# Attention scores by key: where a step's values stand behind the scores, and the row halves that the scores of a step use

## The chip, the cores and the metric

The kernel runs on one core of a Trainium2 chip. Time is device microseconds of one launch. Three runs of the kernel before gave 861.79, 864.0 and 866.49 us (median 864.0). The profiled execution, from which every duration below comes, is a run of its own: 860.52 us.

## The reference

A block of three layers on x of 2 x 1024 tokens by 512: half a feed-forward layer with low-rank adapters, a causal attention layer, and the feed-forward layer again, each behind a layer norm and added to x.

```python
x = x + 0.5 * _L0_ffn_ref(_layernorm(x), ...)
x = x + _L0_attn_ref(_layernorm(x), ...)     # 32 heads of 16, causal softmax, output projection
x = x + 0.5 * _L0_ffn_ref(_layernorm(x), ...)
```

Inside the attention: scores = q kT / 4, those above the diagonal are left out, softmax over the keys, then times v.

## The kernel before, in words

Stage A (norm, first feed-forward, projections to q, k, v in scratch memory) and stage C (output projection, second feed-forward) are not touched. Stage B is the attention: 16 **units** of one batch element and four heads each. The four heads lie as two row halves e = 0, 1 (rows 0 to 63 and 64 to 127 of the packed q and k, the contraction side of TensorE) times two pairs r = 0, 1.

A unit does two things at once.

- **Scores by query** ("tops", `top_scores` L1151, and `diagonal_scores` L1161 and L1166): for the *next* unit, TensorE makes scores of queries by keys in PSUM, in two places of two banks each; VectorE takes the row maxima (`b_top`, L1090, L1095, L1102). They come in 20 jobs, `RING`: a turn, LOW (2), MID (2), two diagonal jobs, FULL (2), a second turn, FULL (6), HIGH (2), two diagonal jobs. After each of the two blocks VectorE joins the maxima (`join`, L1109), TensorE turns them (L1208), VectorE negates them into two parts (L1114, L1116) and the SP queue copies them into rows of the packed q. The turn of one block opens the next unit; the other stands in the middle.
- **Scores by key** (`exp_scores`, L1180): for this unit, TensorE makes the scores of a step of 128 keys, with the negated maximum as two more contraction rows; ScalarE takes exp into `b_probs` (L1050); on diagonal steps GpSimd masks (L1035); then `values` (L1196) multiplies by v and adds up in one PSUM bank. A unit has 12 **steps** s = 0 to 11 and `NE` = 40 score jobs j ("score j" below): four of one pair each, 512 or 384 queries wide, in steps 0, 1 and 4 to 9; two of both pairs, of 256 or 128 queries, in steps 2, 3, 10 and 11. "V4" below is the values of step 4.

Scores by key go through three PSUM banks: score j waits until ScalarE has read score j - 3 (`s_taken`). `b_probs` has three buffers, so ScalarE's first exp of step s waits for the values of step s - 3. `values` waits for the last exp of its step or, on diagonal steps (0 to 3, 8 to 11), for GpSimd's second mask of it. ScalarE takes the sums out of the PSUM bank (`take_out`, L1057) behind j = 4 and j = 16; values of steps 0 and 4, which start a new sum, wait for it.

TensorE executes its queue in program order. The order is written out: 20 **rounds** k = 0 to 19 (`ROUNDS`), called R0 to R19 below. A round issues scores 2k and 2k + 1 beside the ring job that `BESIDE` gives it (`round_of`), or alone (R17, R19 and the whole last unit, `both_banks`); `VALUES` tells which step's values follow a round. In a round with LOW, MID, FULL or HIGH of half e the scores by key are of half 1 - e, interleaved with the tops. So parities of a four-job step are 1, 1, 0, 0, and the values of step 4 stand behind R9, that is behind the fourth score of step 5.

Of the kernel before, what the change touches and what calls it, by code (L numbers as in the profile page):

```python
# [50 lines left out]
PAIRS = HG // 2  # L51
# [820 lines left out]
EXPS = []  # L872
for _s, (_c, _kt) in enumerate(STEPS):
    if _kt < CT * _c + 2:
        EXPS += [(_s, e, (r,)) for e in (1, 0) for r in range(PAIRS)]
    else:
        EXPS += [(_s, e, (0, 1)) for e in (0, 1)]
NE = len(EXPS)
EXP_BANKS = 3
assert NE % EXP_BANKS == 1 and NPACK == EXP_BANKS and NS % PBUF == 0  # L880
LAST_EXP = [max(j for j, job in enumerate(EXPS) if job[0] == s) for s in range(NS)]
ROUNDS = NE // 2


BESIDE = {0: 1, 1: 2, 2: 3, 3: 4, 4: 5, 5: 6, 6: 7, 7: 8, 8: 10, 9: 11, 10: 12, 11: 13, 12: 14, 13: 15, 14: 16, 15: 17,
          16: 18, 18: 19}
AFTER = {7: 9}
VALUES = {0: 10, 1: 11, 3: 0, 5: 1, 6: 2, 7: 3, 9: 4, 11: 5, 13: 6, 15: 7, 17: 8, 19: 9}
assert sorted([0] + list(BESIDE.values()) + list(AFTER.values())) == list(range(NR))


def step_width(s):
    c, kt = STEPS[s]
    return CH - max(0, kt - CT * c) * P


def stage_b(nc, ps, ident, masks, q_scr, k_scr, v_scr, o_scr, pack0, loaded0, woT, x1_scr, start_c, scale):
# [3 lines left out]
    with ExitStack() as ctx:  # L901
# [52 lines left out]
        def ring_at(u, n):  # L954
            return u * NR + (NF + n)

        def place_of(n):
            return n % PLACES
# [4 lines left out]
        def exp_bank(r, j):  # L963
            return EXP_BANK + (r + j) % EXP_BANKS
# [179 lines left out]
        def _(pe):  # L1144
            def rows_of(e, n):
                return slice(e * HALF, e * HALF + n)
# [24 lines left out]
            def exp_scores(u, r, j, n):  # L1171

                s, e, pairs = EXPS[j]
                c, kt = STEPS[s]
                w = step_width(s)
                if n == 0:
                    if j == 0 or j == LAST_EXP[CT - 1] + 1:
                        pe.wait_ge(*neg_in[c][u])
                    pe.wait_ge(*s_taken[u * NE + j - EXP_BANKS])
                mm = pe.matmul(ps[:, exp_bank(r, j), n * w:(n + 1) * w],  # L1180
                               k_pack[r][rows_of(e, SROWS), pairs[n], kt * P:(kt + 1) * P],
                               q_pack[r][rows_of(e, SROWS), c, pairs[n], CH - w:CH], start=True, stop=True)
                if n == len(pairs) - 1:
                    mm.then_inc(s_made.sem, 1)

            def values(u, r, s):
                c, kt = STEPS[s]
                skip = CH - step_width(s)
                if s in DIAG:
                    pe.wait_ge(*masked[(u * len(DIAG) + DIAG.index(s)) * 2 + 1])  # L1190
                else:
                    pe.wait_ge(*s_taken[u * NE + LAST_EXP[s]])
                if kt == 0:
                    pe.wait_ge(*o_taken[2 * u + c - 1])
                for h in range(HG):
                    mm = pe.matmul(ps[32 * h:32 * h + VC, O_BANK, skip:CH], v_pack[r][:, kt, h * VC:(h + 1) * VC],  # L1196
                                   probs[:, s % PBUF, h % 2, h // 2, 0:CH - skip], start=(kt == 0),
                                   stop=(kt == CT * (c + 1) - 1))
                mm.then_inc(pv_made.sem, 1)

            def place_free(n):
                pe.wait_ge(*place_taken[n - PLACES])

            def turn(job, n, place, u):
                c = job[1]
                place_free(n)
                pe.wait_ge(*peak_ok[c][u + (1 - c)])
                pe.transpose(ps[0:HG * CT, 2 * place, 0:P], peak[:, c, :], ident[:, :]).then_inc(place_made.sem, 1)  # L1208

            def both_banks(u, r, k):  # L1210

                a, b = 2 * k, 2 * k + 1
                for n in range(len(EXPS[a][2])):
                    exp_scores(u, r, a, n)
                    exp_scores(u, r, b, n)

            def round_of(u, r, k, n):
                job, place, pack = RING[n], place_of(n), (r + 1) % NPACK
                if job[0] == "diag":
                    if EXPS[2 * k][1] == EXPS[2 * k + 1][1]:  # L1220
                        exp_scores(u, r, 2 * k, 0)
                        place_free(ring_at(u, n))
                        diagonal_scores(job[1], job[2], place, pack)
                        exp_scores(u, r, 2 * k + 1, 0)
                    else:
                        both_banks(u, r, k)
                        place_free(ring_at(u, n))
                        diagonal_scores(job[1], job[2], place, pack)
                    return
                _, e, parts = job  # L1230
                assert EXPS[2 * k][1] == EXPS[2 * k + 1][1] == 1 - e
                widths = [part[3] for part in parts]
                place_free(ring_at(u, n))
                top_scores(e, 0, parts[0], 0, place, pack)
                exp_scores(u, r, 2 * k, 0)
                if len(parts) == 2:
                    top_scores(e, 0, parts[1], widths[0], place, pack)
                mm = top_scores(e, 1, parts[0], 0, place, pack)
                if len(parts) == 1:
                    mm.then_inc(place_made.sem, 1)  # L1240
                exp_scores(u, r, 2 * k + 1, 0)
                if len(parts) == 2:
                    top_scores(e, 1, parts[1], widths[0], place, pack).then_inc(place_made.sem, 1)

            def unit(u, r, i, first, last):
                nr, ni = (r + 1) % NPACK, i + (r + 1) // NPACK
                if not last:
                    pe.wait_ge(*loaded[nr][ni])
                turn(RING[0], ring_at(u, 0), place_of(0), u)
                for k in range(ROUNDS):  # L1250
                    if k in BESIDE and not last:
                        round_of(u, r, k, BESIDE[k])
                    else:
                        both_banks(u, r, k)
                    if k in AFTER and not last:
                        turn(RING[AFTER[k]], ring_at(u, AFTER[k]), place_of(AFTER[k]), u)
                    if k in VALUES:
                        s = VALUES[k]
                        if k > 1:
                            values(u, r, s)  # L1260
                        elif not first:
                            values(u - 1, (r + 2) % NPACK, s)

            pe.wait_ge(*loaded[0][0])
            for n, job in enumerate(FIRST):
# [7 lines left out]
                else:  # L1273
                    _, e, parts = job
# [6 lines left out]
            pe.wait_ge(*ones_in[0])  # L1281
            pe.wait_ge(*o_clear[0])
            over_units(pe, unit)
            values(UNITS - 1, (UNITS - 1) % NPACK, NS - 2)
            values(UNITS - 1, (UNITS - 1) % NPACK, NS - 1)
# [275 lines left out]
```

## Time and profile before

| what | value |
|---|---|
| median of three runs | 864.0 us (861.79 to 866.49) |
| profiled execution | 860.52 us |
| its span, first to last instruction | 858.8 us |
| around the span | 1.7 us |
| granted TensorE clock, mean | 0.947 |
| TensorE matmul busy | 775.9 us, 90% |
| VectorE busy | 583.1 us, 68% |
| ScalarE busy | 419.1 us, 49% |

A busy share is a mean over stages that have different limits, and a matmul counts as busy while it waits in the array's pipeline, so 90% does not say that TensorE is the limit. Stage B lies between about 256 and 735 us of the span. Its unit is read from the repeating rows of the join: the unit's length is the distance between two of them.

### The profile page before, as it was taken

Reading aid. Unit: us, or ns where it says so; the run is one execution under the profiler, and the core shown is the slowest. Engines: PE = TensorE matmul, PEld = TensorE weight load, DVE = VectorE, ACT = ScalarE, POOL = GpSimd, SP = SyncE. Lnnn points to the kernel's source line nnn. Section 1 sums busy time; section 2 is a strip of 40 time slices with the busy share of each in tenths; the row PEclk is TensorE's granted clock in tenths of the full one; section 3 lists DMA queues with packets and bytes.
Section 4 is the critical chain, followed back from the end, with each engine's and each line's share of the span. In section 5 each row is a group of like instructions: output and inputs, shape, how many; then the busy total and the mean of one; then the engine's idle time right before and its main releaser. Section 6 shows DMA issues by size and latency. Waiting matters only on the chain. (4 is left out here: it accounts for less than half of the span.)

```text
span 858.8 us, 17594 instructions
## 1 busy us (share of the span) xinstructions
PE 775.9 (90%) x5356; PEld 490.8 (57%) x5356; DVE 583.1 (68%) x810; ACT 419.1 (49%) x846; POOL 233.3 (27%) x436
## 2 busy tenths in 40 slices
PE   4598999999958899999999999999999999699997
PEld 2477888888845444445444444444544442488886
DVE  4275637566328788888889888888888840556764
ACT  2423223132110577776777777777777775221121
POOL 3242324332200121122211221122211220446441
PEclk9889999999985799999999999999999995699999
DMA  9726336261596625764477545774467027167711
GB/s 283 222 86 182 116 103 207 97 180 68 139 256 81 79 47 74 102 84 68 67 86 101 72 65 65 100 92 63 70 79 102 10 70 159 56 135 171 176 68 49
DMA packets 80338, 92.97 MB, mean 108 GB/s; under 512 B 42812, under 2 KB 44348, under 8 KB 79980
## 3 DMA queue, kind: packets, MB, share of 16 engines
q1 hardware_dynamic: 80300, 92.48, 53.3%
q8 instruction: 21, 0.34, 0.2%
q14 instruction: 17, 0.14, 0.1%
HBM read 56.96 MB, written 34.87 MB: 107 GB/s over the span
## 5 line engine op out<-in xcount | busy, mean ns | idle before, releaser
L1050 ACT ACTIVATE b_probs<-ps 128x512 f32<-128x512 f32 (+2 forms) x640 | 312.5, 558 | 159.0 <-PE ps L1180 153.7
L1102 DVE TENSOR_REDUCE b_top<-ps 128x2 f32<-128x1024 f32 (+2 forms) x256 | 232.5, 954 | 25.9 <-PE ps L1151 25.2
L1035 POOL TENSOR_SCALAR_AFFINE_SELECT b_probs<-b_probs 128x256 f32<-128x256 f32 x256 | 101.2, 406 | 373.9 <-ACT b_probs L1050 371.2
L1180 PE MATMUL ps<-b_q_pack,b_k_pack 50*128 50x512 f32 (+1 forms) x480 | 137.4, 401 | 0.1
L1151 PE MATMUL ps<-b_k_pack,b_q_pack 48*128 48x512 f32 (+3 forms) x400 | 100.2, 370 | 9.7 <-DVE b_top L1102 9.7
L1090 DVE TENSOR_REDUCE b_top<-ps 128x8 f32<-128x1024 f32 x64 | 77.1, 1223 | 39.6 <-PE ps L1166 39.6
L1196 PE MATMUL ps<-b_probs,b_v_pack 128*17 128x512 f32 (+1 forms) x960 | 101.4, 494 | 0.2
L1151 PEld LDWEIGHTS ps<-b_k_pack,b_q_pack 48*128 48x128 f32 x400 | 60.7, 191 | 64.5 <-DVE b_top L1102 46.5
L1180 PE MATMUL ps<-early_q_pack,early_k_pack 50*128 50x512 f32 (+3 forms) x288 | 86.6, 428 | 2.9 <-ACT b_probs L1050 2.6
L1180 PEld LDWEIGHTS ps<-b_q_pack,b_k_pack 50*128 50x128 f32 x480 | 66.2, 185 | 39.0 <-ACT b_probs L1050 37.8
L1151 PE MATMUL ps<-early_k_pack,early_q_pack 48*128 48x512 f32 (+3 forms) x240 | 64.0, 396 | 18.4 <-PEq L271 9.9
L1151 PEld LDWEIGHTS ps<-early_k_pack,early_q_pack 48*128 48x128 f32 x240 | 38.7, 206 | 50.8 <-DVE b_top L1102 30.2
L1196 PE MATMUL ps<-b_probs,early_v_pack 128*17 128x512 f32 (+3 forms) x576 | 66.4, 539 | 0.3
L1180 PEld LDWEIGHTS ps<-early_q_pack,early_k_pack 50*128 50x128 f32 x288 | 41.7, 199 | 38.7 <-ACT b_probs L1050 28.5
L548 ACT ACTIVATE a_parts<-ps,a_b_qk 128x512 fp32r<-128x512 f32 x32 | 22.0, 688 | 76.9 <-PE ps L92 63.5
L499 ACT ACTIVATE a_x_t<-ps 128x512 fp32r<-128x512 f32 x31 | 17.8, 598 | 64.8 <-PE ps L734 64.8
L1370 ACT ACTIVATE c_x_t<-ps 128x512 fp32r<-128x512 f32 x16 | 9.6, 599 | 65.5 <-PE ps L1490 65.5
L451 POOL TENSOR_TENSOR a_var_eps<-a_moments,small 128x1 f32<-128x1 f32 x32 | 8.2, 255 | 118.1 <-DVE a_moments L590 118.1
L1161 PE MATMUL ps<-hide,pick 64*128 64x512 bf16 (+1 forms) x256 | 39.1, 341 | 0.4 <-DVE b_top L1102 0.3
L626 DVE TENSOR_TENSOR a_v_tile<-ps,a_biases 128x512 f32<-128x512 f32 x16 | 11.0, 690 | 41.6 <-DMA v_scr<-a_v_tile 36.4
L1095 DVE TENSOR_REDUCE b_top<-ps 128x4 f32<-128x1024 f32 x32 | 37.7, 1218 | 0.2
L92 PE MATMUL ps<-a_x_t,a_w_q_hi 128*128 128x512 f32 x128 | 32.6, 390 | 2.5 <-DVE a_v_tile L626 2.5
(130 smaller groups left out, 1199.0 us busy)
## 6 DMA issues: line engine op xcount, KB each, us to landing
q_scr<-a_parts SPq DMA_DIRECT2D x16, 512.0 KB, 3.9
k_scr<-a_parts SPq DMA_DIRECT2D x16, 512.0 KB, 2.8
b_q_pack<-q_scr SPq DMA_DIRECT2D x60, 128.0 KB, 5.5
b_k_pack<-k_scr SPq DMA_DIRECT2D x60, 128.0 KB, 5.8
early_q_pack<-q_scr SPq DMA_DIRECT2D x36, 128.0 KB, 5.7
early_k_pack<-k_scr SPq DMA_DIRECT2D x36, 128.0 KB, 6.2
v_scr<-a_v_tile SPq DMA_DIRECT2D x16, 272.0 KB, 4.7
a_x_in<-x SPq DMA_DIRECT2D x16, 256.0 KB, 2.6
```

The costliest lines, as they stand in the source:

```text
L92: last = pe.matmul(psum, left(a, ic), right(b, ic), start=(n == 0 and ic == 0), stop=(done is not None and n == len(terms) - 1 and ic == N ...
L499: act.activation(x_t[0][:, :, at:at + P], ps[:, 2 + n % 2, :].rearrange("p (c n) -> p c n", c=NI), ACT.Copy).then_inc(t_hi.sem, 1)
L548: act.activation(parts[:, j % QKBUF, 0, :], ps[:, 4 + j % 4, :], ACT.Identity, bias=b_qk[:, kq, j % NI:j % NI + 1]).then_inc(qk_hi.sem, 1)
L1035: pool.affine_select(out=diagonal, in_=diagonal, compare_op=ALU.is_ge, fill=0.0, base=0, pattern=[[0, PAIRS], [1, P]], channel_multiplier= ...
L1050: act.activation(probs[:, s % PBUF, e, pairs[0]:pairs[-1] + 1, 0:w], ps[:, exp_bank(r, j), 0:len(pairs) * w].rearrange("p (r n) -> p r n", ...
L1090: dve.tensor_reduce(dst, banks.rearrange("p e (q n) -> p e q n", n=P), AX.X, ALU.max).then_inc(place_taken.sem, 1)
L1095: dve.tensor_reduce(dst, banks.rearrange("p r (c n) -> p r c n", c=2), AX.X, ALU.max).then_inc(place_taken.sem, 1)
L1102: last = dve.tensor_reduce(kinds(kind, 1, 1)[:, e, :, 0, q], banks[:, :, at:at + w], AX.X, ALU.max)
L1151: return pe.matmul(ps[:, 2 * place + r, at:at + w], q_pack[pack][rows_of(e, KROWS), c, r, q * P:(q + 1) * P], k_pack[pack][rows_of(e, KROW ...
L1161: pe.matmul(to, pick[rows_of(e, HALF), (half + e) % 2, :], above.unsqueeze(1).to_broadcast([HALF, CT, P - a]), start=half == 0, stop=False)
L1180: mm = pe.matmul(ps[:, exp_bank(r, j), n * w:(n + 1) * w], k_pack[r][rows_of(e, SROWS), pairs[n], kt * P:(kt + 1) * P], q_pack[r][rows_of( ...
L1196: mm = pe.matmul(ps[32 * h:32 * h + VC, O_BANK, skip:CH], v_pack[r][:, kt, h * VC:(h + 1) * VC], probs[:, s % PBUF, h % 2, h // 2, 0:CH - ...
```

## The change

The list of scores now begins a step with one score of half 0, then two of half 1, then one of half 0 (parities 0, 1, 1, 0). Score 0 is issued alone, in front of R0; a round k issues scores 2k + 1 and 2k + 2, so that both are still of the half that its ring job doesn't use; there are 19 rounds, and score 39 is issued alone behind the last. From step 4 on, the values of a step stand one round earlier, behind the third score of the next step.

```diff
-        EXPS += [(_s, e, (r,)) for e in (1, 0) for r in range(PAIRS)]
+        EXPS += [(_s, 0, (0,)), (_s, 1, (0,)), (_s, 1, (1,)), (_s, 0, (1,))]
...
-ROUNDS = NE // 2
+ROUNDS = NE // 2 - 1
...
-VALUES = {0: 10, 1: 11, 3: 0, 5: 1, 6: 2, 7: 3, 9: 4, 11: 5, 13: 6, 15: 7, 17: 8, 19: 9}
+VALUES = {0: 10, 1: 11, 3: 0, 5: 1, 6: 2, 7: 3, 8: 4, 10: 5, 12: 6, 14: 7, 16: 8, 18: 9}
...
             def both_banks(u, r, k):
-                a, b = 2 * k, 2 * k + 1
+                a, b = 2 * k + 1, 2 * k + 2
                 for n in range(len(EXPS[a][2])):
                     exp_scores(u, r, a, n)
-                    exp_scores(u, r, b, n)
+                    if len(EXPS[a][2]) == len(EXPS[b][2]):
+                        exp_scores(u, r, b, n)
+                if len(EXPS[a][2]) != len(EXPS[b][2]):
+                    for n in range(len(EXPS[b][2])):
+                        exp_scores(u, r, b, n)
...
                 top_scores(e, 0, parts[0], 0, place, pack)
-                exp_scores(u, r, 2 * k, 0)
+                for m in range(len(EXPS[a][2])):
+                    exp_scores(u, r, a, m)
...
                 turn(RING[0], ring_at(u, 0), place_of(0), u)
+                for m in range(len(EXPS[0][2])):
+                    exp_scores(u, r, 0, m)
                 for k in range(ROUNDS):
...
                             values(u - 1, (r + 2) % NPACK, s)
+                for m in range(len(EXPS[NE - 1][2])):
+                    exp_scores(u, r, NE - 1, m)
```

TensorE's order at the start of a unit (unit 0): the turn, then R0 with the LOW job of half 0. L1208 and L1210 are the turn, L1151 and L1153 tops, L1180 and L1182 scores by key. Before:

```order
L1208 MATMUL ps<-ident,b_peak 16x128
L1151 MATMUL ps<-b_k_pack,b_q_pack 128x384
L1180 MATMUL ps<-early_q_pack,early_k_pack 128x512
L1151 MATMUL ps<-b_k_pack,b_q_pack 128x128
L1151 MATMUL ps<-b_k_pack,b_q_pack 128x384
```

and now:

```order
L1210 MATMUL ps<-ident,b_peak 16x128
L1182 MATMUL ps<-early_q_pack,early_k_pack 128x512
L1153 MATMUL ps<-b_k_pack,b_q_pack 128x384
L1182 MATMUL ps<-early_q_pack,early_k_pack 128x512
L1153 MATMUL ps<-b_k_pack,b_q_pack 128x128
L1153 MATMUL ps<-b_k_pack,b_q_pack 128x384
```

Score 0 moved from between R0's tops to a place in front of all of them.

TensorE's order at the end of a unit (unit 0), from the first diagonal job of the second block (L1161 and L1166, now L1163 and L1168) to the last values of the unit (L1196, now L1198). Before, from R16:

```order
L1180 MATMUL ps<-early_q_pack,early_k_pack 128x384
L1161 MATMUL ps<-hide,pick 128x512 x2
L1161 MATMUL ps<-hide,pick 128x4x64 x2
L1166 MATMUL ps<-b_k_pack,b_q_pack 128x128 x8
L1180 MATMUL ps<-early_q_pack,early_k_pack 128x384 x3
L1196 MATMUL ps<-b_probs,early_v_pack 17x512 x4
L1180 MATMUL ps<-early_q_pack,early_k_pack 128x256 x4
L1161 MATMUL ps<-hide,pick 128x512 x2
```

and now, from the second half of R16:

```order
L1182 MATMUL ps<-early_q_pack,early_k_pack 128x384
L1198 MATMUL ps<-b_probs,early_v_pack 17x512 x4
L1182 MATMUL ps<-early_q_pack,early_k_pack 128x384
L1182 MATMUL ps<-early_q_pack,early_k_pack 128x256 x3
L1182 MATMUL ps<-early_q_pack,early_k_pack 128x128
L1182 MATMUL ps<-early_q_pack,early_k_pack 128x256
L1182 MATMUL ps<-early_q_pack,early_k_pack 128x128
L1163 MATMUL ps<-hide,pick 128x512 x2
```

Between V8 and the second diagonal job stood four score matmuls (scores 36 and 37); now seven stand there (scores 35 to 38, of which 38 waits for ScalarE to have read 35).

## Rows read from the trace of the kernel before

**Rows 1.** Page, part 1: busy us, share of the span, instructions of each engine.

```profile
PE 775.9 (90%) x5356; PEld 490.8 (57%) x5356; DVE 583.1 (68%) x810; ACT 419.1 (49%) x846; POOL 233.3 (27%) x436
```

**Rows 2.** Windows: stretch, length, busy of PE, PEld, DVE, ACT, POOL, clock, DMA share, GB/s.

```profile
500.00:600.00 100.00, 93.77 (x872) 47.17 (x868) 83.01 (x104) 72.74 (x153) 24.43 (x62) 1.00 0.57 76
641.60:670.60 29.00, 27.34 (x234) 13.40 (x234) 23.11 (x29) 20.43 (x42) 6.31 (x17) 0.94 0.55 76
710.00:720.00 10.00, 9.28 (x33) 2.04 (x32) 0.20 (x1) 5.70 (x12) 0.00 (x0) 0.52 0.76 173
```

**Rows 3.** Timeline of VectorE: start, length, instruction; the join that opens a unit.

```profile
504.27 0.21 DVE L1109 TENSOR_REDUCE b_peak<-b_top 128x16 f32<-128x48 f32 x1
531.74 0.21 DVE L1109 TENSOR_REDUCE b_peak<-b_top 128x16 f32<-128x48 f32 x1
698.40 0.21 DVE L1109 TENSOR_REDUCE b_peak<-b_top 128x16 f32<-128x48 f32 x1
```

**Rows 4.** Timeline, start of one unit: turn, R0, first maxima.

```profile
504.63 0.27 PE L1208 MATMUL ps<-ident,b_peak 128*16 128x128 f32 x1 [0.51 <-DVE b_peak L1109]
504.82 0.44 PE L1151 MATMUL ps<-early_k_pack,early_q_pack 48*128 48x384 f32 x1
504.94 0.49 PE L1180 MATMUL ps<-b_q_pack,b_k_pack 50*128 50x512 f32 x1
504.95 0.18 PEld L1151 LDWEIGHTS ps<-early_k_pack,early_q_pack 48*128 48x128 f32 x1
505.74 0.96 DVE L1102 TENSOR_REDUCE b_top<-ps 128x2 f32<-128x768 f32 x1 [0.22 <-PE ps L1151]
```

**Rows 5.** Timeline of the last unit: two scores of one half back to back.

```profile
698.95 0.72 PE L1180 MATMUL ps<-early_q_pack,early_k_pack 50*128 50x512 f32 x2
```

**Rows 6.** Timeline of the same unit: diagonal maxima, R6 and the values behind it.

```profile
511.25 2.35 DVE L1090 TENSOR_REDUCE b_top<-ps 128x8 f32<-128x1024 f32 x2 [0.72 <-PE ps L1166]
...
513.02 0.18 PEld L1151 LDWEIGHTS ps<-early_k_pack,early_q_pack 48*128 48x128 f32 x1 [0.64 <-DVE b_top L1090]
...
513.69 0.63 PE L1196 MATMUL ps<-b_probs,b_v_pack 128*17 128x256 f32 x8
```

**Rows 7.** Timeline of the same unit: R8, take-out, V4, then R12 to R14.

```profile
516.29 0.18 PEld L1151 LDWEIGHTS ps<-early_k_pack,early_q_pack 48*128 48x128 f32 x1 [0.88 <-DVE b_top L1102]
...
517.40 0.59 ACT L1057 ACTIVATE b_o_t<-ps 128x512 f32<-128x512 f32 x1
...
518.04 0.13 PEld L1196 LDWEIGHTS ps<-b_probs,b_v_pack 128*17 128x17 f32 x8 [0.30 <-ACT b_o_t L1057]
...
521.63 0.18 PEld L1151 LDWEIGHTS ps<-early_k_pack,early_q_pack 48*128 48x128 f32 x1 [0.85 <-DVE b_top L1102]
...
522.17 2.06 ACT L1050 ACTIVATE b_probs<-ps 128x512 f32<-128x512 f32 x4 [0.54 <-PE ps L1180]
...
522.82 0.18 PEld L1180 LDWEIGHTS ps<-b_q_pack,b_k_pack 50*128 50x128 f32 x1 [0.32 <-ACT b_probs L1050]
...
523.25 0.13 PEld L1196 LDWEIGHTS ps<-b_probs,b_v_pack 128*17 128x17 f32 x8 [0.24 <-ACT b_probs L1050]
...
524.23 0.18 PEld L1151 LDWEIGHTS ps<-early_k_pack,early_q_pack 48*128 48x128 f32 x1 [0.85 <-DVE b_top L1102]
```

**Rows 8.** Timeline of the same unit's end: R16, V8, R18, last diagonal maxima.

```profile
526.82 0.18 PEld L1180 LDWEIGHTS ps<-b_q_pack,b_k_pack 50*128 50x128 f32 x1 [0.85 <-ACT b_probs L1050]
...
527.30 0.49 ACT L1050 ACTIVATE b_probs<-ps 128x384 f32<-128x384 f32 x1 [0.47 <-PE ps L1180]
...
528.21 0.13 PEld L1196 LDWEIGHTS ps<-b_probs,b_v_pack 128*17 128x17 f32 x8 [0.19 <-issue]
...
529.20 0.30 PEld L1180 LDWEIGHTS ps<-b_q_pack,b_k_pack 50*128 50x128 f32 x4 [0.85 <-ACT b_probs L1050]
...
529.54 0.11 PEld L1161 LDWEIGHTS ps<-hide,pick 64*128 64x128 bf16 x4
...
530.49 1.23 DVE L1090 TENSOR_REDUCE b_top<-ps 128x8 f32<-128x1024 f32 x1 [1.22 <-PE ps L1166]
```

More of the change, by code:

```diff
@@ L1219, in round_of @@
                 if job[0] == "diag":
-                    if EXPS[2 * k][1] == EXPS[2 * k + 1][1]:
-                        exp_scores(u, r, 2 * k, 0)
+                    if len(EXPS[2 * k + 1][2]) == len(EXPS[2 * k + 2][2]) == 1:
+                        exp_scores(u, r, 2 * k + 1, 0)
                         place_free(ring_at(u, n))
                         diagonal_scores(job[1], job[2], place, pack)
-                        exp_scores(u, r, 2 * k + 1, 0)
+                        exp_scores(u, r, 2 * k + 2, 0)
                     else:
@@ L1230, in round_of @@
                 _, e, parts = job
-                assert EXPS[2 * k][1] == EXPS[2 * k + 1][1] == 1 - e
+                a, b = 2 * k + 1, 2 * k + 2
+                assert EXPS[a][1] == EXPS[b][1] == 1 - e
                 widths = [part[3] for part in parts]
@@ L1234, in round_of @@
                 top_scores(e, 0, parts[0], 0, place, pack)
-                exp_scores(u, r, 2 * k, 0)
+                for m in range(len(EXPS[a][2])):
+                    exp_scores(u, r, a, m)
                 if len(parts) == 2:
@@ L1240, in round_of @@
                     mm.then_inc(place_made.sem, 1)
-                exp_scores(u, r, 2 * k + 1, 0)
+                for m in range(len(EXPS[b][2])):
+                    exp_scores(u, r, b, m)
                 if len(parts) == 2:
```

## The prediction

> **What bounds the kernel now.** I read the page's busy shares first [rows 1]: TensorE 90%, VectorE 68%, ScalarE 49%, so none is a plain limit. Then the windows [rows 2]: inside stage B, 500 to 600 us, VectorE is busy 83% and ScalarE 73% at the full clock (1.00, 2.4 GHz). Three engines that are all so full and none complete point to a loop of waits. Third the timeline of VectorE: the joins that open two units stand at 504.27 and 531.74, 27.47 us apart, and the last at 698.40 [rows 3]. A unit is repeated 16 times, 15 with scores by query; a microsecond saved or lost per unit is 15 in the time. Last the timeline of one unit, read by the question which wait ends last.
>
> There are three kinds of stretch. At the start of a unit VectorE is the chain: the turn waits for the join [rows 4], and VectorE's first maxima, at 505.74, wait 0.22 us for R0's tops. In the middle (R8 to R16) a loop through ScalarE and TensorE decides. R12 starts at 521.63, ScalarE's first exp behind V5 at 522.17 (0.54 later), the score that needs its bank at 522.82 (0.65 later), V6 at 523.25 (0.43 later), R14 at 524.23 (0.98 later): 2.60 us per two rounds, with all waits accounted for [rows 7]. At the end TensorE is the chain: VectorE stands idle 1.22 us before the last diagonal maxima, 530.49 [rows 8], and from there join, turn and the next unit follow.
>
> **The change part by part.** Instructions are as many as before; only TensorE's order, and with it ScalarE's and GpSimd's, changes. VectorE's and the SP queue's orders stay, with the loads and stores that SP issues. Four terms per unit.
>
> *Score 0 in front of R0.* R0's first top is of half 0, and so is score 0: they use the same rows, and the top can't run beside it. Two scores of one half take 0.72 us together where one takes 0.49 [rows 4, 5], so the second starts 0.23 behind the first. VectorE already waits for R0 here, so nothing covers this: **+0.23 us**. Bounds: 0.12, the lag of score 0 behind the first top (504.82 to 504.94), and 0.49, a whole matmul.
> The Trainium skill, "TensorE: Matmul & The Clock Gate", Part 3, The mechanism, says that a weight load overlaps matmuls in flight only if its row group differs. The load at 504.95 runs 0.18 us on the half of the top that is in flight from 504.82 to 505.26 [rows 4], so this trace does not show that limit; by the rule the load would add 0.18 per unit, 2.7 in all, and the sum would be 10.5.
>
> *R0 to R8.* VectorE carries the delay through LOW; R3, which it releases, has one more score matmul (score 8 has two parts), R5 has one fewer but a 512-wide one on one half. From VectorE's 511.25 to R6 at 513.02 the same diagonal jobs and V1 stand [rows 6]. Four scores of 256 take 0.34 us from 529.20 to 529.54 [rows 8], so a matmul more or less is 0.08: I take **+0.05**, bounds -0.08 and +0.16. ScalarE gets scores 12 and 16 sooner, but nothing there waits for it. The two masks of a step follow its third and fourth exp now; the values behind them come a round later than that, with one exception below.
>
> *R8 to R16.* Before: 516.29 to 526.82, 10.53 us [rows 7, 8]. It holds a wait of V4 for the take-out: 517.40 plus 0.64 is 518.04 [rows 7]. Now score 16 is in R7 and the take-out over before V4; V4 stands directly behind R8. A round without a wait takes 0.67 (R6, 513.02 to 513.69 [rows 6]), V4 0.98 as V6, then three double rounds of the loop, each 2.60, then R15 alone, 0.67 and a little for its narrow parts, 0.70. Is the loop itself shorter? The score in front of V5 is 22, which waits for exp 19, the first score behind V4: the same three steps as 20 and 23 before. So it stays at 2.60. Sum 0.67 + 0.98 + 7.80 + 0.70 = 10.15: **-0.38**. Bounds: -0.20 (each plain round at 0.76, by the slower start behind a wait) and -1.10 (the loop falls by 0.24 a double round, to the 2.36 that I estimate from 2.35 for two maxima [rows 6]).
>
> *R16 to the last diagonal maxima.* Before: 526.82 to 530.49, 3.67 us [rows 8]. V8 started 1.39 behind R16 with four scores in between; now three, so about 0.20 less (a 384-wide score at 0.23 x 384/512 is 0.17): 1.19. V8 itself 0.99 (528.21 to 529.20). Now comes what is new. Score 35 stands behind V8, and the diagonal job stands behind score 38, which needs 35's bank. Score 35 reaches ScalarE 0.48 later (526.82 to 527.30), and from its exp to the load that needs the bank I count 0.55: 0.65 for a width of 512 (522.17 to 522.82), less the 0.10 between the 0.59 of a 512-wide operation [rows 7] and the 0.49 of a 384-wide one. Then three short matmuls, 0.17 to 0.25, and the diagonal job, 0.95 (529.54 to 530.49). 1.19 + 0.99 + 0.48 + 0.55 + 0.20 + 0.95 = 4.36: **+0.69**. VectorE has nothing else to do there: it was idle before and waits longer, and join, turn and the next unit are queued behind. Bounds: -0.20 (the wait is covered, only the earlier V8 stays) and +1.1 (V8 also waits for its second mask, one 0.4 us operation behind exp 31: by my count the mask is ready just when V8 is, so it costs nothing or a part of that).
>
> The sum per unit is 0.23 + 0.05 - 0.38 + 0.69 = 0.59 us. I shade it to 0.52, because each of the small lags at the end can overlap a little. Fifteen units: +7.8 us. The last unit has no maxima to wait for; the take-out saves it some tenths, score 39 behind V9 costs as much: nothing. Against the profiled execution, 860.5, that is 868.3. That execution was 3.5 below the median of the runs shown, so for a median of runs: 864.0 + 7.8 = **871.8 us**.
>
> **The rivals.** *The end costs nothing (faster).* Its place is score 38, its price 0.89 us a unit between +0.69 and -0.20. If ScalarE has read score 35 when TensorE arrives at 38, the sum is 0.23 + 0.05 - 0.38 - 0.20 = -0.30, times 15 is -4.5, and 859.5 us. It decides from the point where 35's exp ends within about 0.3 us of V8's end. For it: ScalarE stands idle then. Against it: 0.48 from load to exp and 0.49 of exp are seen in the same round, 527.30 [rows 8], and TensorE's order is fixed.
>
> *The loop goes to VectorE's pace (no change).* If V behind the third score takes ScalarE's wait out of the loop, three double rounds save 0.24 each, 0.72 a unit: 0.52 - 0.72 = -0.20, times 15 is -3.0, and 861.0 us. For it: TensorE waits 0.32 and 0.24 for ScalarE just in front of V6 [rows 7]. Against it: the distance of three banks is the same in either order. That the change would thus not do what its place suggests, a V that waits less, is part of my forecast in all but V4.
>
> *The clock falls (much slower).* In one unit, 641.60 to 670.60, the clock was 0.94 in the mean, and it took 29.0 us in place of 27.47; in the last unit, where TensorE has only scores and values and waits for ScalarE, the clock is 0.52, near the lower level of 1.2 GHz [rows 2, 3]. TensorE will wait about 0.5 us longer in each unit's end. If that cost every unit such a dip, 15 x 1.5 = 22 more: 894. Against it: the 1.2 us idle of each unit now leaves the clock at 1.00 in most.
> The Trainium skill, the same page, HAM oscillation, holds that short repeated waits of TensorE can throttle the clock again and again; by it every unit would carry the 1.5. The trace agrees for the one unit of that row, and not for the 500 to 600 us stretch, where the clock is 1.00 [rows 2].
>
> **How the numbers follow.** Forecast 0.66, the end that costs nothing 0.14, the loop at VectorE's pace 0.15, the clock 0.05. The forecast's own range is 866.5 to 877.5: per unit 0.17 to 0.9. A change under 0.5%, 4.3 us, can't be told from none here. Of the forecast 0.06 lies under that; of the second case 0.03 and of the third 0.12 are within it. So faster 0.14, same 0.21, slower 0.65. The range over the cases is 860.5 to 877.5; it leaves out most of the first rival and the clock.
>
> **What would show it.** In the profile after: a unit of about 28.0 us by the joins; VectorE's idle time before the last diagonal maxima near 1.7 to 1.9 in place of 1.22, with TensorE's load of a 128-wide score there waiting for ScalarE; 0.45 in place of 0.22 us before the first maxima of a unit; no wait of V4 for the take-out; double rounds still at 2.60. The forecast is wrong if the end is not longer than 3.7 us from R16, or if double rounds fall to 2.4.

## The result and the profile after

The changed kernel takes 876.9 us in the median (873.5 to 889.3, 10 executions), the kernel before 865.9 beside it (861.8 to 871.0, 10). The ratio is 1.0137, its 95% interval 1.0094 to 1.0180: 11.9 us slower, 8.1 to 15.6. All ratios leave out executions that took over 1.5% longer than the fastest of their kernel (after: 886.4 and 889.3), the medians keep them. The forecast was 7.8, just outside that interval. Of the 5.1 between the median and the 871.8 of the forecast, 1.9 is the kernel before: 864.0 in the median of the three runs that the forecast started from, 865.9 in these ten. The profiled execution took 874.4 us, its span is 872.7. Busy times are nearly those of before [rows 1]; TensorE shows 13 us more:

```profile
PE 789.0 (90%) x5356; PEld 501.7 (57%) x5356; DVE 585.5 (67%) x810; ACT 422.3 (48%) x846; POOL 235.4 (27%) x436
```

The joins that open two units, and the last one, from VectorE's timeline after (columns as in [rows 3]):

```profile
509.62 0.21 DVE L1111 TENSOR_REDUCE b_peak<-b_top 128x16 f32<-128x48 f32 x1
537.87 0.21 DVE L1111 TENSOR_REDUCE b_peak<-b_top 128x16 f32<-128x48 f32 x1
...
707.19 0.21 DVE L1111 TENSOR_REDUCE b_peak<-b_top 128x16 f32<-128x48 f32 x1
```

A unit now takes 28.25 us in place of 27.47 [rows 3]; the median of the 14 units between the first and the last is 28.22, before 27.48. The next rows are the end of one unit after, all engines, and the start of the next; they answer to [rows 8] and [rows 4]:

```profile
503.80 0.18 PEld L1182 LDWEIGHTS ps<-b_q_pack,b_k_pack 50*128 50x128 f32 x1
...
504.53 0.41 POOL L1037 TENSOR_SCALAR_AFFINE_SELECT b_probs<-b_probs 128x256 f32<-128x256 f32 x1 [0.72 <-ACT b_probs L1052]
...
505.13 0.13 PEld L1198 LDWEIGHTS ps<-b_probs,b_v_pack 128*17 128x17 f32 x8 [0.18 <-POOL b_probs L1037]
...
506.12 0.47 PEld L1182 LDWEIGHTS ps<-b_q_pack,b_k_pack 50*128 50x128 f32 x4 [0.85 <-ACT b_probs L1052]
...
506.59 1.84 ACT L1052 ACTIVATE b_probs<-ps 128x384 f32<-128x384 f32 x4 [0.86 <-PE ps L1182]
507.13 0.29 PEld L1182 LDWEIGHTS ps<-b_q_pack,b_k_pack 50*128 50x128 f32 x3 [0.55 <-ACT b_probs L1052]
...
507.36 0.16 PEld L1163 LDWEIGHTS ps<-hide,pick 64*128 64x128 bf16 x4
...
508.36 1.23 DVE L1092 TENSOR_REDUCE b_top<-ps 128x8 f32<-128x1024 f32 x1 [1.88 <-PE ps L1168]
...
509.97 0.27 PE L1210 MATMUL ps<-ident,b_peak 128*16 128x128 f32 x1 [0.52 <-DVE b_peak L1111]
...
511.26 0.96 DVE L1104 TENSOR_REDUCE b_top<-ps 128x2 f32<-128x768 f32 x1 [0.39 <-PE ps L1153]
```

From R16 (503.80) to the last diagonal maxima (508.36) are 4.56 us, before 3.67 [rows 8]. V8 starts at 505.13, behind an idle 0.18 that the profile puts down to GpSimd's mask (504.53 to 504.94); score 35 follows at 506.12; ScalarE starts on it at 506.59; the load of score 38 needs its bank and waits 0.55 until 507.13; only then comes the diagonal job, 507.36. VectorE stands idle 1.88 us before the maxima, before 1.22. The first maxima of the next unit start 1.64 behind the join (511.26 to 509.62), before 1.47.

The middle of the unit, where the change does gain, from the same trace after (take-out, R8, V4, R9, R11, R15; it answers to [rows 7]):

```profile
521.50 0.60 ACT L1059 ACTIVATE b_o_t<-ps 128x512 f32<-128x512 f32 x1
...
521.96 0.18 PEld L1153 LDWEIGHTS ps<-early_k_pack,early_q_pack 48*128 48x128 f32 x1 [0.88 <-DVE b_top L1104]
...
522.70 0.13 PEld L1198 LDWEIGHTS ps<-b_probs,b_v_pack 128*17 128x17 f32 x8 [0.36 <-issue]
...
523.68 0.18 PEld L1153 LDWEIGHTS ps<-early_k_pack,early_q_pack 48*128 48x128 f32 x1 [0.85 <-issue]
...
526.28 0.18 PEld L1153 LDWEIGHTS ps<-early_k_pack,early_q_pack 48*128 48x128 f32 x1 [0.85 <-DVE b_top L1104]
...
531.48 0.18 PEld L1153 LDWEIGHTS ps<-early_k_pack,early_q_pack 48*128 48x128 f32 x1 [0.85 <-DVE b_top L1104]
```

The take-out is over before V4, which waits for nothing but TensorE's own queue. The double rounds are 2.60 long (523.68 to 526.28, and twice that to 531.48), as before. R8 to R16, at 532.05, takes 10.09 us in place of 10.53.

So a unit's account after is: join to R8 +0.32 (12.34 against 12.02), R8 to R16 -0.44, R16 to the maxima +0.89, maxima to join 0.00, together +0.77; by the median units +0.74. Fifteen units make 11.1 to 11.6. That is the price at the full clock. Added up as they ran, the 14 units are 8.9 longer than before (395.0 against 386.2), not 10.4, because the kernel before has units at a lower clock among them (see the last section).

More is in the last unit, which I had set to nothing. There are no maxima behind which work could stand; the clock is at its lower level (0.50). Its end after: V8, score 39, GpSimd's last mask and first scaling for stage C, the last take-out, VectorE's w_out_lo (a part of stage C's weights), the fourth scaling by itself, the first w_out matmul:

```profile
738.99 0.15 PEld L1198 LDWEIGHTS ps<-b_probs,early_v_pack 128*17 128x17 f32 x8 [0.33 <-POOL b_probs L1037]
...
744.12 0.50 PEld L1182 LDWEIGHTS ps<-early_q_pack,early_k_pack 50*128 50x128 f32 x2 [1.26 <-ACT b_probs L1052]
...
745.39 0.41 POOL L1037 TENSOR_SCALAR_AFFINE_SELECT b_probs<-b_probs 128x256 f32<-128x256 f32 x1 [1.16 <-ACT b_probs L1052]
745.76 6.98 POOL L196 TENSOR_TENSOR o_in<-o_in,r_in 128x512 f32<-128x512 f32 x4
...
746.54 0.60 ACT L1059 ACTIVATE b_o_t<-ps 128x512 f32<-128x512 f32 x1 [1.32 <-PE ps L1198]
...
748.97 2.65 DVE L1142 TENSOR_TENSOR w_out_lo<-w_out_raw,w_out_hi 128x2048 fp32r<-128x2048 f32 x1 [30.21 <-ACT w_out_hi L1072]
749.43 3.31 POOL L196 TENSOR_TENSOR o_in<-o_in,r_in 128x512 f32<-128x512 f32 x1
...
754.55 2.07 PE L92 MATMUL ps<-w_out_lo,c_x_t 128*128 128x512 f32 x4 [8.07 <-DVE c_x_t L1423]
```

and the same place before:

```profile
731.52 4.94 POOL L196 TENSOR_TENSOR o_in<-o_in,r_in 128x512 f32<-128x512 f32 x4
...
733.10 0.60 ACT L1057 ACTIVATE b_o_t<-ps 128x512 f32<-128x512 f32 x1 [2.21 <-PE ps L1196]
...
735.21 1.26 POOL L196 TENSOR_TENSOR o_in<-o_in,r_in 128x512 f32<-128x512 f32 x1
735.53 3.08 DVE L1140 TENSOR_TENSOR w_out_lo<-w_out_raw,w_out_hi 128x2048 fp32r<-128x2048 f32 x1 [25.33 <-ACT w_out_hi L1070]
...
740.39 2.07 PE L92 MATMUL ps<-w_out_lo,c_x_t 128*128 128x512 f32 x4 [7.35 <-DVE c_x_t L1410]
```

From the take-out to the first w_out matmul pass 8.01 us, before 7.29. The scaling that stage C begins with stands on GpSimd behind the last mask, and score 39, which that mask belongs to, now stands behind V9. The scaling is four operations, x4 in one row; the fourth takes 3.31 after and 1.26 before. After, it starts behind VectorE's w_out_lo (748.97) and runs beside it; before, it starts in front of it (735.21 against 735.53). In all 14 profiles the fourth takes 3.30 to 3.32 where it starts behind w_out_lo and 1.26 or 1.27 where it starts in front. So a scaling that begins a little later also becomes 2.0 longer.

### The profile page after: what moved, and what is told of

It reads as the page before. It is cut to its first block and busy times, and to the rows that moved or that the text cites. A ratio compares the mean times of both kernels' runs of the same rounds, so it can differ in the third digit from the quotient of the medians.

```text
span 872.7 us, 17594 instructions
## 1 busy us (share of the span) xinstructions
PE 789.0 (90%) x5356; PEld 501.7 (57%) x5356; DVE 585.5 (67%) x810; ACT 422.3 (48%) x846; POOL 235.4 (27%) x436
## 5 line engine op out<-in xcount | busy, mean ns | idle before, releaser
L1182 PE MATMUL ps<-b_q_pack,b_k_pack 50*128 50x512 f32 (+2 forms) x480 | 138.6, 396 | 3.5 <-ACT b_probs L1052 3.5
L1153 PE MATMUL ps<-b_k_pack,b_q_pack 48*128 48x512 f32 (+3 forms) x400 | 100.7, 368 | 9.8 <-DVE b_top L1104 9.8
L1153 PEld LDWEIGHTS ps<-b_k_pack,b_q_pack 48*128 48x128 f32 x400 | 61.2, 190 | 71.7 <-DVE b_top L1104 48.1
L1198 PE MATMUL ps<-b_probs,b_v_pack 128*17 128x512 f32 (+1 forms) x960 | 100.8, 491 | 0.0
L1182 PE MATMUL ps<-early_q_pack,early_k_pack 50*128 50x512 f32 (+3 forms) x288 | 90.9, 441 | 3.7 <-ACT b_probs L1052 3.7
L1182 PEld LDWEIGHTS ps<-b_q_pack,b_k_pack 50*128 50x128 f32 x480 | 68.6, 184 | 39.2 <-ACT b_probs L1052 36.6
L1153 PE MATMUL ps<-early_k_pack,early_q_pack 48*128 48x512 f32 (+3 forms) x240 | 64.7, 396 | 18.0 <-PEq L271 9.5
L1153 PEld LDWEIGHTS ps<-early_k_pack,early_q_pack 48*128 48x128 f32 x240 | 39.1, 206 | 54.4 <-DVE b_top L1104 31.5
L1198 PE MATMUL ps<-b_probs,early_v_pack 128*17 128x512 f32 (+3 forms) x576 | 69.0, 555 | 0.1
L1182 PEld LDWEIGHTS ps<-early_q_pack,early_k_pack 50*128 50x128 f32 x288 | 45.0, 207 | 41.3 <-ACT b_probs L1052 26.0
L1163 PE MATMUL ps<-hide,pick 64*128 64x512 bf16 (+1 forms) x256 | 41.6, 341 | 0.4 <-DVE b_top L1104 0.3
```

The source lines that it names most:

```text
L1153: return pe.matmul(ps[:, 2 * place + r, at:at + w], q_pack[pack][rows_of(e, KROWS), c, r, q * P:(q + 1) * P], k_pack[pack][rows_of(e, KROW ...
L1163: pe.matmul(to, pick[rows_of(e, HALF), (half + e) % 2, :], above.unsqueeze(1).to_broadcast([HALF, CT, P - a]), start=half == 0, stop=False)
L1182: mm = pe.matmul(ps[:, exp_bank(r, j), n * w:(n + 1) * w], k_pack[r][rows_of(e, SROWS), pairs[n], kt * P:(kt + 1) * P], q_pack[r][rows_of( ...
```

## The experiments

In this table, first unit is the stretch between the first two joins, unit the median of the 14 that follow, behind the last what is left of the span from the last join on. Ratios are to the kernel before on the same chip; the profile is one execution, the ratio rests on 6 to 12.

| kernel | ratio (95%) | first unit | unit | behind the last |
|---|---|---|---|---|
| before, profile 1 / 2 | 1 | 29.98 / 31.41 | 27.48 / 27.48 | 160.4 / 163.9 |
| after, profile 1 / 2 | 1.0137 (1.0094-1.0180) | 30.55 / 38.60 | 28.22 / 28.22 | 165.5 / 165.1 |
| after, V8 behind R17 | 1.0119 (1.0075-1.0162) | 32.67 | 27.73 | 163.1 |
| the same again | 1.0083 (1.0042-1.0125) | 38.16 | 27.72 | 165.9 |
| after, score 0 before the turn | 1.0164 (1.0112-1.0216) | 36.18 | 27.98 | 165.2 |
| after, V8 behind the last diagonal job | 1.0033 (0.9990-1.0077) | 29.70 | 27.52 | 166.0 |
| before, V8 behind the last diagonal job | 1.0134 (1.0096-1.0171) | 37.78 | 27.85 | 162.9 |
| after, values in the rounds of before | 1.0064 (1.0030-1.0099) | 36.64 | 27.69 | 163.9 |
| before, last diagonal job first, V8 behind it | 0.9917 (0.9873-0.9962) | 33.75 | 27.08 | 156.1 |
| after, last diagonal job first | 0.9975 (0.9932-1.0019) | 35.78 | 27.43 | 166.3 |
| the same, score 0 before the turn | 0.9921 (0.9872-0.9969) | 29.34 | 27.19 | 165.9 |
| after, V9 behind score 39 | one execution, 870.6 | 30.56 | 28.22 | 162.8 |

The median unit of one kernel comes back within 0.01 us (three kernels, two profiles of each); the first unit and the stretch behind the last join do not, so the unit is the finer measure here, and the ratio the coarse one.

**V8 one round later.** My theory: V8 in R16 pulled score 35 behind itself, and with it the chain from score 35 through ScalarE to score 38 ahead of the diagonal job. The rival: V8's wait for its mask, or VectorE's start. Edit to the changed kernel:

```diff
-... 14: 7, 16: 8, 18: 9}
+... 14: 7, 17: 8, 18: 9}
```

> The changed kernel with V8 alone put back behind R17 (score 36), so that scores 35 and 36 stand in front of it again; all else as changed. Theory (the end of the unit, where the last diagonal job waits for score 38, which waits for the exp of 35 behind V8, carries the loss): from R16 to the last diagonal maxima 3.9 us in place of 4.56, the unit 27.6 in place of 28.24, the time 10 us under the changed kernel and within 3 us of the kernel before. Rival (the loss sits elsewhere: in the last unit's clock, in the masks, in the order of halves): the time stays at 1.0 to 1.4% above before although the wait is gone.

Timeline of this kernel, R16, V8 and the last maxima:

```profile
531.06 0.18 PEld L1182 LDWEIGHTS ps<-b_q_pack,b_k_pack 50*128 50x128 f32 x1
...
532.87 0.13 PEld L1198 LDWEIGHTS ps<-b_probs,b_v_pack 128*17 128x17 f32 x8
...
535.13 1.23 DVE L1092 TENSOR_REDUCE b_top<-ps 128x8 f32<-128x1024 f32 x1 [1.40 <-PE ps L1168]
```

R16 to the maxima falls from 4.56 to 4.07 (expected 3.9), and the unit by as much, to 27.73 (expected 27.6): the unit's part is nearly met. The time is not: 1.0119 where at most 3 us, 1.0035, was expected, and the profile has the rest in its first unit and behind its last join. I ran the kernel once more to see whether that was chance.

> The changed kernel with V8 behind R17 in place of R16, the same kernel as in the first of these experiments, to see whether its time above what its units explain was chance: units again at 27.7. If the time comes from the units and the rest was the chance of when the clock changes level in the first and last unit, the median lies 3 to 6 us above the kernel before and the first unit or the stretch behind the last join differs by over 2 us from 32.67 and 163.1; if the order of V8 itself costs at the ends, the median is again 8 to 12 above and both stretches return within 1 us.

The units are 27.72, the first unit 38.16 (by 5.5 longer), the ratio 1.0083. So the ends change from execution to execution of one kernel. Fifteen units of +0.25 and the last unit's 1.1 (below) make 4.9 us; with the 14 units as they ran (388.1 and 388.0 against 386.2 and 386.1) it is 3.3. Measured are 10.3 (6.5 to 14.0) the first time and 7.2 (3.7 to 10.9) the second, worked out from the ratios and the medians of before beside them, 862.7 and 869.7; the medians themselves differ by 7.0 and 5.4. The 4.9 lies in the second interval and not in the first, the 3.3 in neither; what is left over is not settled.

**Score 0 before the turn.** Edit to the changed kernel (score 0 needs nothing of the turn):

```diff
-                turn(RING[0], ring_at(u, 0), place_of(0), u)
                 for m in range(len(EXPS[0][2])):
                     exp_scores(u, r, 0, m)
+                turn(RING[0], ring_at(u, 0), place_of(0), u)
```

> The changed kernel with score 0 issued in front of the turn that opens the unit, while TensorE waits for the join anyway. Theory (score 0 in front of R0 delays VectorE's first maxima): first maxima 1.47 us behind the join in place of 1.64, 0.17 to 0.23 us less per unit, 2.6 to 3.5 us less than the changed kernel, so about 1.0% above before. Rival (those maxima wait for the negation, not for TensorE): no change of the unit.

```profile
513.72 0.21 DVE L1111 TENSOR_REDUCE b_peak<-b_top 128x16 f32<-128x48 f32 x1
...
515.10 1.29 DVE L1104 TENSOR_REDUCE b_top<-ps 128x2 f32<-128x768 f32 x2
```

Join to first maxima is 1.38 in place of 1.64, and a unit 0.24 shorter: score 0's place does cost about a quarter of a microsecond. The time shows nothing of it: 1.0164 where about 1.010 was expected (first unit 36.2).

**V8 out of the end altogether.** In the changed kernel, and as a rival's test in the kernel before, V8 goes behind the last diagonal job. If V8 is what stands in the way there, both must gain. (In the changed kernel every entry becomes a list, and the loop over rounds goes through it.)

```diff
-... 14: 7, 16: 8, 18: 9}
+... 14: (7,), 18: (8, 9)}
```

> The changed kernel with V8 moved behind the last diagonal job, directly in front of V9; all else as changed. Theory (what TensorE does between R16 and the last diagonal job sets the unit's end): from R16 to the last diagonal maxima about 3.0 us in place of 4.56; the turn is then held up by V8, V9 and score 39 (1.9 us behind the diagonal job against 1.6 of maxima and join), so the unit falls by about 1.2 us, the time by 18 us against the changed kernel, to 0.7 to 0.9% under the kernel before. Rival (VectorE or ScalarE is the bound at the end): less than 5 us gained on the kernel with V8 behind R17.

```profile
528.28 0.18 PEld L1182 LDWEIGHTS ps<-b_q_pack,b_k_pack 50*128 50x128 f32 x1
...
529.66 0.29 PEld L1182 LDWEIGHTS ps<-b_q_pack,b_k_pack 50*128 50x128 f32 x2 [0.20 <-ACT b_probs L1052]
...
530.27 0.18 PEld L1182 LDWEIGHTS ps<-b_q_pack,b_k_pack 50*128 50x128 f32 x1 [0.31 <-ACT b_probs L1052]
...
530.65 0.29 PEld L1182 LDWEIGHTS ps<-b_q_pack,b_k_pack 50*128 50x128 f32 x3 [0.20 <-ACT b_probs L1052]
...
531.87 1.23 DVE L1092 TENSOR_REDUCE b_top<-ps 128x8 f32<-128x1024 f32 x1 [0.92 <-PE ps L1168]
```

R16 to the maxima is 3.59, 0.97 shorter, not the 1.5 expected. The scores behind R16 now wait for ScalarE, three times in these rows. Unit 27.52, 0.70 shorter, not 1.2; the time is 0.3% above the kernel before, where 0.7 to 0.9% under it was expected, so this expectation missed.

The same in the kernel before:

```diff
-... 15: 7, 17: 8, 19: 9}
+... 15: 7, 18: 8, 19: 9}
```

> The kernel before with one entry changed: V8 behind R18, that is behind the last diagonal job, in place of behind R17. Theory: the last diagonal maxima start about 1 us earlier, the turn is then held up by V8, scores 38 and 39 and V9, and the unit falls by 0.5 us to 27.0: 7 to 8 us, 0.9%, under the kernel before. Rival (the end of the unit before was not bound by TensorE): no change.

```profile
512.30 0.18 PEld L1180 LDWEIGHTS ps<-b_q_pack,b_k_pack 50*128 50x128 f32 x1 [0.85 <-ACT b_probs L1050]
...
514.28 0.18 PEld L1180 LDWEIGHTS ps<-b_q_pack,b_k_pack 50*128 50x128 f32 x1 [0.78 <-ACT b_probs L1050]
...
514.66 0.29 PEld L1180 LDWEIGHTS ps<-b_q_pack,b_k_pack 50*128 50x128 f32 x3 [0.20 <-ACT b_probs L1050]
...
515.93 1.23 DVE L1090 TENSOR_REDUCE b_top<-ps 128x8 f32<-128x1024 f32 x1 [1.20 <-PE ps L1166]
```

My expectation is refuted: slower, and the end no shorter, 3.63 against 3.67. V8's microsecond had covered ScalarE's work on scores 33 and 34, whose banks scores 36 and 37 need; without it these wait 0.78 and 0.20. (The same edit in the changed kernel, against V8 behind R17, gained 0.2 a unit.) The values are not ballast in front of the diagonal job but the cover of its scores. So the theory had to be put otherwise: what costs is that the job which VectorE waits for stands, in TensorE's order, behind scores that wait for ScalarE.

**The parts of the change.** Two more profiles of both kernels stand in the table's first rows.

> The kernel before, profiled again. Theory (the unit's length at the full clock is a property of the order, the clock at both ends of stage B is not): units 27.4 to 27.5 as in the first profile; the first unit (29.98 before) and the stretch from the last join to the end (160.4) may differ by microseconds. Rival (the ends belong to the order too): both within 0.5 us of the first profile.

> The changed kernel, profiled again. Theory: units 28.1 to 28.3 again, 0.75 us above before, which times 15 is 11.3 us and the whole measured loss; the first unit and the stretch from the last join to the end (165.5 in the first profile) differ between executions by microseconds. Rival (the change makes the clock fall earlier in the last unit, 5 us in every execution): 165 to 166 again.

Units reproduce, and the first unit differs by 1.4 and 8.1 us, as expected. Behind the last join the kernel before differs by 3.5; the changed kernel comes back at 165.1, as the rival had it. Over the whole table that stretch is 163.1 to 166.3 in the eight profiles with V9 in front of score 39 and 156.1 to 163.9 in the six with V9 behind it. So some of it belongs to the order; how much, beyond the 1.1 below, is not settled.

Then the change's new parities with the values in the rounds of before:

```diff
-... 7: 3, 8: 4, 10: 5, 12: 6, 14: 7, 16: 8, 18: 9}
+... 7: 3, 9: 4, 11: 5, 13: 6, 15: 7, 17: 8}
...
                for m in range(len(EXPS[NE - 1][2])):
                    exp_scores(u, r, NE - 1, m)
+                values(u, r, 9)
```

> The changed order of halves alone, score 0 in front of R0 and score 39 at the end included, with the values at the rounds they had before: V4 to V8 behind R9, R11, R13, R15, R17, that is behind the fifth score of the next step, and V9 behind score 39. Theory: +0.32 us up to R8 as in the changed kernel, R8 to R16 about 10.4 (no take-out wait, else as before), the end 3.9 to 4.1 as with V8 behind R17: unit 27.9 to 28.0, the time 6 to 8 us above before, so that both parts of the change cost. Rival (the halves are harmless, only the early values cost): unit 27.5.

A unit is 27.69: of the +0.74, the parities with score 0 in front cost 0.21, the earlier values 0.53. Both theory (27.9 to 28.0) and rival (27.5) missed; the time, 1.0064 or 5.5 us (2.6 to 8.6), agrees with the theory's 6 to 8. V8 alone, put back by one round, had given 0.49 of the 0.53.

**The diagonal job in front of its waiting scores.** If the restated theory holds, the last diagonal job at the head of R18 must bring the end down whatever V8 does. In the kernel before, with V8 behind it:

```diff
+                    elif k == 18:
+                        place_free(ring_at(u, n))
+                        diagonal_scores(job[1], job[2], place, pack)
+                        both_banks(u, r, k)
...
-... 15: 7, 17: 8, 19: 9}
+... 15: 7, 18: 8, 19: 9}
```

> The kernel before with the last diagonal job issued first in R18, in front of scores 36 and 37, and V8 behind R18. Theory (the exp of the scores in front of the diagonal job must be hidden, there by V8; here the job waits for no exp at all): the last diagonal maxima start when VectorE is free, about 2.45 us behind R16 in place of 3.67; the turn is then held up by scores 36 to 39, V8 and V9, so the unit falls by 0.5 us to 27.0 and the time by 7 us, 0.8% under before. Rival (ScalarE, starved while the job and V8 stand in front of its scores, pushes V9 and the turn back): unit 27.4 to 27.9, no gain.

```profile
557.38 0.18 PEld L1180 LDWEIGHTS ps<-early_q_pack,early_k_pack 50*128 50x128 f32 x1 [0.85 <-ACT b_probs L1050]
...
558.60 2.35 DVE L1090 TENSOR_REDUCE b_top<-ps 128x8 f32<-128x1024 f32 x2 [0.51 <-PE ps L1166]
560.99 0.21 DVE L1109 TENSOR_REDUCE b_peak<-b_top 128x16 f32<-128x48 f32 x1
...
562.30 0.28 PE L1208 MATMUL ps<-ident,b_peak 128*16 128x128 f32 x1
```

VectorE has no wait left between its two diagonal maxima (x2 in one row, 2.35), and the join comes 3.61 behind R16, where the maxima alone used to start at 3.67. The unit is 27.08, as expected, and the kernel beats both: 0.9917. Not all of it comes home: the turn now stands 1.31 behind the join, since scores 36 to 39, V8 and V9 are in TensorE's queue ahead of it. Against the same kernel with V8 alone moved (27.85), the place of the diagonal job is worth 0.77 a unit.

In the changed kernel, the first four lines of that edit alone, V8 left in R16:

> The changed kernel with one thing altered: in R18 the last diagonal job is issued in front of scores 37 and 38, not behind them. V8 stays behind score 34, score 0 in front of R0. Theory (the job stood behind score 38, which waits for the exp of score 35, and 35 stands behind V8): R16 to the last diagonal maxima 3.6 us in place of 4.56, unit 27.25 in place of 28.22; the time 14 us under the changed kernel, 0.2 to 0.4% under the kernel before. Rival (V8's wait for its mask, or the place of V8 as such, carries the loss): unit 27.8 to 28.2.

```profile
534.20 0.18 PEld L1182 LDWEIGHTS ps<-b_q_pack,b_k_pack 50*128 50x128 f32 x1
...
535.54 0.13 PEld L1198 LDWEIGHTS ps<-b_probs,b_v_pack 128*17 128x17 f32 x8 [0.19 <-POOL b_probs L1037]
...
537.98 1.23 DVE L1092 TENSOR_REDUCE b_top<-ps 128x8 f32<-128x1024 f32 x1 [1.11 <-PE ps L1168]
```

R16 to the maxima is 3.78 in place of 4.56, unit 27.43, and V8 still waits 0.19 for its mask. Taking scores 37 and 38 from in front of the job is thus worth 0.78 us, the 0.55 of 38's wait and the 0.23 of its short matmuls, as much as the whole loss of 0.74. The expectation was 3.6, 27.25 and 0.2 to 0.4% under the kernel before; the ratio, 0.9975, has an interval that reaches over 1. V8's place by itself, or its mask, does not make the loss: both are as in the changed kernel here. With V8 put back the loss went as well (27.73), so it takes the two together: V8 in front of score 35, and the job behind score 38.

With score 0 before the turn as well:

> As the run with the last diagonal job in front of scores 37 and 38, and score 0 also in front of the turn that opens a unit. Theory: both terms go, unit 27.0, the time 0.6 to 0.8% under the kernel before, like the kernel before with its diagonal job first. Rival (with the end shortened, score 0 in front of the turn holds the turn up): unit 27.2 to 27.4, no better than without.

The unit is 27.19, 0.24 better than without; expected were 27.0, and 27.2 to 27.4 by the rival. The ratio is 0.9921, as expected: the changed kernel too is faster than the one before once these two orders are mended.

**The last unit.** V9 behind score 39 in the changed kernel, everything else kept:

```diff
-... 14: 7, 16: 8, 18: 9}
+... 14: 7, 16: 8}
...
                for m in range(len(EXPS[NE - 1][2])):
                    exp_scores(u, r, NE - 1, m)
+                values(u, r, 9)
```

> The changed kernel with V9 behind score 39, as the kernel before has it; all other values stay where the change put them. Read in the last unit, at the lower clock level, from the first load of V8 to the first w_out matmul of stage C: 15.56 us in the changed kernel (738.99 to 754.55). If score 39 behind V9 makes GpSimd's last mask and its scaling late, as I read the changed kernel's trace, this stretch falls by 0.6 to 0.9, to about 14.8. If the end of the last unit is set by the values themselves (V9 to V11 one after another) it stays within 0.2 of 15.56. Units by the joins: 28.1 to 28.4 in either case, since score 39 or V9 is the last work of TensorE in front of the turn; time of one run within 870 to 885.

```profile
736.43 0.15 PEld L1198 LDWEIGHTS ps<-b_probs,early_v_pack 128*17 128x17 f32 x8 [0.33 <-POOL b_probs L1037]
...
742.00 4.94 POOL L196 TENSOR_TENSOR o_in<-o_in,r_in 128x512 f32<-128x512 f32 x4
...
743.57 0.60 ACT L1059 ACTIVATE b_o_t<-ps 128x512 f32<-128x512 f32 x1 [2.27 <-PE ps L1198]
...
750.87 2.07 PE L92 MATMUL ps<-w_out_lo,c_x_t 128*128 128x512 f32 x4 [7.37 <-DVE c_x_t L1424]
```

V8 to the first w_out matmul is 14.44, 1.12 less than the changed kernel's 15.56, a little more than I expected; from the take-out it is 7.30, as before. Units stay at 28.22. In both, TensorE works at the lower level up to the take-out (0.50), and what follows up to w_out is GpSimd's, ScalarE's and VectorE's work, so this one comparison of single profiles is fair. GpSimd's fourth scaling starts in front of w_out_lo again, and the four take 4.94.

## Why the forecast was right in kind and too small

*Where it failed.* The wait of score 38 and its place were right. What failed are three sizes. The terms of the sum gave 0.59 a unit where 0.77 was measured in the unit shown and 0.74 in the median: R0 to R8 was 0.10 short, R8 itself 0.07, the short scores and the last diagonal job 0.08. The shading to 0.52 was for an overlap that did not come. The last unit was put at nothing.

*The direction and its mechanism were right.* Each sign that the prediction named came: the wait of a 128-wide score's load for ScalarE, VectorE's idle 1.88 (said: 1.7 to 1.9), 0.39 before the first maxima (said: 0.45), no wait of V4, double rounds of 2.60. The three rivals fell: the end did cost, the loop did not change, and no unit of the two profiles after, the first set aside, lies over 28.31, so the clock took nothing from them. (The rule on short waits, which the prediction puts under HAM oscillation, stands in the Trainium skill, "TensorE: Matmul & The Clock Gate", in the section behind that one, A second HAM failure mode. These units, at a granted clock of 1.00, show none of it.)

*Score 0 in front of R0, +0.23:* 0.17 in join to first maxima, 0.24 to 0.26 when taken away. Right. By the rule of the Trainium skill, "TensorE: Matmul & The Clock Gate", Part 3, The mechanism, on weight loads it would have been 0.41; the trace after does not show that: the load of the first top runs its 0.18 from 510.31, beside score 0's matmul on the same half, which starts at 510.21.

*R0 to R8, +0.05:* 0.15 (0.32 less 0.17). Within the bounds given, and 0.10 short.

*R8 to R16, -0.38:* -0.44. Right, by the step named; R8 took 0.74 (said 0.67) and R15 0.57 (said 0.70), so two small errors cancel.

*R16 to the last diagonal maxima, +0.69: mis-sized, it is +0.89.* Part by part: R16 to V8 1.33 (said 1.19), V8 0.99 (0.99), score 35 to exp 0.47 (0.48), exp to the load of 38 0.54 (0.55), the short scores 0.23 (0.20), the job 1.00 (0.95). 0.14 of the missing 0.20 is V8's start, but R15 is 0.13 shorter in the term before: from R15 to V8 are 1.90, and the sum had 1.89. That is luck in part. The prediction counted three scores between the start of R16 and V8 where there are two (33 and 34, as the order printed with the change has it), and took the mask at nothing. The profile puts 0.18 in front of V8 down to the mask; 0.19 of idle stands there before too, put down to TensorE's own issuing [rows 8], so the mask's own share is not shown. What is left of the 0.20 is the short scores and the job, 0.08.

*The shading from 0.59 to 0.52: wrong.* None of the lags overlapped; every one was added, and the unit came to 0.74. Over 15 units, 0.74 in place of 0.52 is 3.3 us, of the 4.1 that the forecast missed.

*The last unit, "nothing": wrong by 1.1.* The prediction weighed score 39 behind V9 against the take-out on TensorE alone. The end there runs through GpSimd: mask of score 39, scaling, split, w_out. 15 x 0.74 + 1.1 = 12.2, against 11.9 (8.1 to 15.6) measured; with the 14 units as they ran, 8.9 + 0.74 + 1.1 = 10.7. Both lie within the interval, so the times do not tell them apart.

## What to carry to other kernels

A block of matmuls that waits for nothing is cover for the engine that the scores behind it wait for; before moving it, list what then stands behind it in the queue, and which of that another engine waits for. Moving the block alone gave 0.49 a unit in one kernel and cost 0.37 in the other. The cure that held in both was to put the job that the other engine waits for ahead of the instructions that may have to wait (0.78 and 0.77). And a replay of an order in which each step waits for the one before is summed as it comes, with no allowance for overlap; its last repetition, where the usual consumer is missing, is replayed by itself, over every engine.

## What the runs showed of the chip that I had not expected

The first unit took 29.3 to 38.6 us from execution to execution, of the same kernel too (after: 30.55 and 38.60), while the median of the 14 that follow came back to 0.01. The windows of the two profiles after, first unit in each (columns as in [rows 2]); first the one of 30.55:

```profile
282.00:312.00 30.00, 28.53 (x218) 14.69 (x218) 22.85 (x27) 19.79 (x40) 6.01 (x15) 0.86 0.55 69
```

and the one of 38.60:

```profile
282.00:321.00 39.00, 37.35 (x225) 18.97 (x223) 23.57 (x30) 20.84 (x42) 6.44 (x16) 0.61 0.40 53
```

The granted clock is 0.86 in the mean in one and 0.61 in the other: it comes up from the lower level early or late in the same work. That makes 8 us, two thirds of what this change costs, in a stretch that the change hardly touches. What makes it early or late stays open. Single units within are met too: 28.96 among 27.48 in the kernel before (its clock 0.94 [rows 2]), and four of 28.95 to 30.15 where V8 had gone behind the last diagonal job there, which is part of why that kernel was 1.3% slower with units only 0.37 longer.

Such units are not spread evenly. Each of the five profiles whose V4 to V7 stand in the rounds of before has one to four of them among its 14 units (28.68 to 30.15: two of the kernel before, two of its variants, and the changed kernel with the values in the old rounds). None of the nine profiles with the earlier values has one. So on this count the change gives back about 1.5 us an execution in the two pairs of profiles, the contrary of the third rival. Why the earlier values go with a steadier clock was not tested.
